# Causal attention over stacked pairs of heads, in one block with its projections

## The edit

The heads now go by pairs (8 pairs for 4 groups). A pair's two heads lie over each other in one stack: rows 0 to 50 and rows 64 to 114, with the padding row and two parts of the maximum directly behind the 48 product rows. The matmuls contract over 48 or 51 rows and alternate between the two halves. The diagonal mask is added by two matmuls of 64 rows in place of one of 128. The stacks are filled by DMAs from the parts in SBUF, 24 of them for each pair and 8 partitions each, and not through DRAM; a pair's transfers are issued two pairs ahead, behind the maxima's transfers of an earlier pair. Projections and attention are one block. The maximum (the shift) is cut in two parts: ScalarE copies it out twice and GpSimd subtracts. Ahead of the loop stand the first pair's 32 maxima and 18 of the second; in the loop each of the pair's 16 steps has two. Sums are copied by ScalarE; even and odd key tiles add up in separate columns and are joined by a matmul with a matrix of zeros and ones.

```diff
-NH = 4
-GROUPS = HEADS // NH
+NH = 2
+PAIRS = HEADS // NH
 PRODUCTS = ((0, 0), (1, 0), (2, 0), (0, 1), (1, 1), (0, 2))
 KPROD = D_C * len(PRODUCTS)
...
-PAD_ROW, MAX_ROW, ROWS = KPROD, 96, 99
+PAD_ROW, MAX_ROW, ROWS = KPROD, KPROD + 1, KPROD + 3
...
-            pool.memset(r.q_all[0:MAX_ROW, :, :], 0.0).then_inc(sem.rows_cleared, 1)
-            pool.memset(r.k_all[:, :, :], 1.0).then_inc(sem.rows_cleared, 1)
+            pool.memset(r.k_rows[:, :], -1.0).then_inc(sem.rows_cleared, 1)
             pool.wait_ge(sem.rows_loaded, 32)
-            pool.tensor_copy(r.k_row[:, :], r.k_row_f[:, :]).then_inc(sem.rows_cast, 1)
+            pool.wait_ge(sem.rows_cleared, 1)
+            pool.tensor_copy(r.k_rows[0:1, :], r.k_row_f[:, :]).then_inc(sem.rows_cast, 1)
...
-def by_dimension(parts, heads):
-    return parts[heads.start * D_C:heads.stop * D_C].rearrange("(h e) t -> e h t", e=D_C)
-def stack_keys(engine, r, sem, i, heads):
-    engine.dma_start(r.k_all[i * D_C:(i + 1) * D_C, heads, :], by_dimension(r.d_k[PRODUCTS[i][1]], heads)
-                     ).then_inc(sem.stack_loaded[min(heads.start, 1)], 16)
-def stack_queries(engine, r, sem, i, heads):
-    engine.dma_start(r.q_all[i * D_C:(i + 1) * D_C, heads, :], by_dimension(r.d_q[PRODUCTS[i][0]], heads)
-                     ).then_inc(sem.stack_loaded[2 + min(heads.start, 1)], 16)
-def causal_projections(nc, r, sem):
+STACKED = 16 * 2 * NH * len(PRODUCTS)
+def stack_keys(engine, r, sem, u, parts):
+    for i, (_, part) in enumerate(PRODUCTS):
+        if part in parts:
+            for a in range(NH):
+                at, head = 64 * a + i * D_C, NH * u + a
+                engine.dma_start(r.k_all[at:at + D_C, u, :], r.k_parts[head * D_C:(head + 1) * D_C, part, :]).then_inc(sem.stacked[u % 4], 16)
+def stack_queries(engine, r, sem, u, parts):
+    for i, (part, _) in enumerate(PRODUCTS):
+        if part in parts:
+            for a in range(NH):
+                at, head = 64 * a + i * D_C, NH * u + a
+                engine.dma_start(r.q_all[at:at + D_C, u, :], r.q_parts[head * D_C:(head + 1) * D_C, part, :]).then_inc(sem.stacked[u % 4], 16)
+def causal_attention(nc, r, sem):
...
+    MAXES = [(qt, kb, a) for qt in range(WTILES) for kb in range(BLOCKS) for a in range(NH)]
+    NM, NSTEP = len(MAXES), TILES
+    NTILE = NSTEP // 2
+    WFIRST = TILES - WTILES
+    LEAD, TURN = 18, 9
+    def maxima_by(g):
+        return min(PAIRS * NM, NM + LEAD + 2 * (g + 1))
+    def max_bank(k):
+        turns = [*maxb, *banks[0:4]] if k < NM else maxb
+        return len(turns), turns[k % len(turns)]
+    def max_keys(qt, kb):
+        return min(BT, (WFIRST + qt + 1) * P - kb * BT)
+    def first_query(kt):
+        return max(FIRST_Q, (kt - WFIRST) * P)
+    def rows(a, n):
+        return slice(64 * a, 64 * a + n)
...
-            for part in range(3):
-                sp.wait_ge(sem.k_part_ready[part], BLOCKS)
-                sp.dma_start(r.d_k[part], r.k_parts[:, part, :]).then_inc(sem.k_stored[part], 16)
-            for i, (_, part) in enumerate(PRODUCTS):
-                sp.wait_ge(sem.k_stored[part], 16)
-                stack_keys(sp, r, sem, i, slice(0, NH))
+            def place_maxima(m):
+                sp.wait_ge(sem.max_cut, m + 1)
+                for a in range(NH):
+                    for i in range(2):
+                        at = 64 * a + MAX_ROW + i
+                        sp.dma_start(r.q_all[at:at + 1, m, :].rearrange("p (q t) -> p q t", t=P),
+                                     r.max_parts[a * WTILES:(a + 1) * WTILES, i, :]).then_inc(sem.max_placed, 16)
+            sp.wait_ge(sem.k_part_ready[0], BLOCKS)
+            stack_keys(sp, r, sem, 0, (0,))
+            sp.wait_ge(sem.q_part_ready, 1)
+            stack_queries(sp, r, sem, 0, (0,))
+            sp.wait_ge(sem.k_part_ready[1], BLOCKS)
+            stack_keys(sp, r, sem, 0, (1,))
+            sp.wait_ge(sem.k_part_ready[2], BLOCKS)
+            sp.wait_ge(sem.q_part_ready, 3)
+            stack_keys(sp, r, sem, 1, range(3))
+            stack_queries(sp, r, sem, 1, range(3))
+            for m in range(PAIRS):
+                place_maxima(m)
+                u = m + 2
+                if u < PAIRS:
+                    if u >= 4:
+                        sp.wait_ge(sem.stacked[u % 4], STACKED)
+                    stack_keys(sp, r, sem, u, range(3))
+                    stack_queries(sp, r, sem, u, range(3))
+            sp.wait_ge(sem.max_placed, 16 * 2 * NH * PAIRS)
+        @block.gpsimd
+        def _(pool):
+            pool.wait_ge(sem.base_loaded, 16)
+            scale_tables(pool, r, sem, 0)
+            for m in range(PAIRS):
+                pool.wait_ge(sem.max_copied, 2 * (m + 1))
+                wait(pool, sem.max_placed, 16 * 2 * NH * m)
+                pool.tensor_tensor(r.max_parts[:, 1, :], r.max_rows[:, :], r.max_parts[:, 0, :], ALU.subtract).then_inc(sem.max_cut, 1)
...
+            def hide(bank, cols, a, way, first):
+                for s in range(2):
+                    mm = pe.matmul(bank[:, cols], r.ident_split[rows(a, 64), s, :], r.causal_bf[rows(a, 64), way, s, first:P], start=False, stop=s == 1,
+                                   skip_group_check=True)
+                return mm
+            def maximum(k):
+                m, (qt, kb, a) = k // NM, MAXES[k % NM]
+                keys = max_keys(qt, kb)
+                deep, bank = max_bank(k)
+                if k % NM == 0:
+                    pe.wait_ge(sem.stacked[m % 4], STACKED * (m // 4 + 1))
+                wait(pe, sem.part_max_done, k - deep + 1 if k < NM or k >= NM + deep else NM)
+                diag = kb == BLOCKS - 1
+                mm = pe.matmul(bank[:, 0:keys], r.q_all[rows(a, MAX_ROW), m, qt * P:(qt + 1) * P], r.k_all[rows(a, MAX_ROW), m, kb * BT:kb * BT + keys],
+                               start=True, stop=not diag, skip_group_check=True)
+                if diag:
+                    mm = hide(bank, slice(keys - P, keys), a, 0, 0)
+                mm.then_inc(sem.max_scored, 1)
+            def turn_maxima(m):
+                pe.wait_ge(sem.max_reduced, m + 1)
+                wait(pe, sem.outputs_taken, m - 1)
+                wait(pe, sem.max_copied, 2 * m)
+                pe.transpose(misc[0:NH * WTILES, 0:P], r.max_c[:, :], r.ident[:, :]).then_inc(sem.max_turned, 1)
+            def weights(g, a):
+                n, kt = divmod(g, NSTEP)
+                q0 = first_query(kt)
+                wait(pe, sem.exp_done, g - 1)
+                bank = banks[2 * (g % 2) + a]
+                diag = kt >= WFIRST
+                mm = pe.matmul(bank[:, q0:BT], r.k_all[rows(a, ROWS), n, kt * P:(kt + 1) * P], r.q_all[rows(a, ROWS), n, q0:BT],
+                               start=True, stop=not diag, skip_group_check=True)
+                if diag:
+                    q1 = (kt - WFIRST + 1) * P
+                    mm = hide(bank, slice(q0, q1), a, 1, P - (q1 - q0))
+                mm.then_inc(sem.weights_scored, 1)
+            def values(j):
+                n, first = j // NTILE, j % NTILE == 0
+                pe.wait_ge(sem.exp_done, 2 * j + 2)
+                if first:
+                    wait(pe, sem.acc_copied, n)
+                for side in range(2):
+                    kt = 2 * (j % NTILE) + side
+                    q0 = first_query(kt)
+                    for a in range(NH):
+                        v0 = (kt * HEADS + n * NH + a) * (D_C + 1)
+                        to = V_COLS * (NH * side + a)
+                        mm = pe.matmul(acc[to:to + V_COLS, q0:BT], r.v_flat[:, v0:v0 + V_COLS], r.weights[:, (2 * j + side) % 4, a, q0:BT],
+                                       start=first, stop=j % NTILE == NTILE - 1, skip_group_check=True)
+                mm.then_inc(sem.valued, 1)
+            def turn_outputs(n):
+                pe.wait_ge(sem.acc_copied, n + 1)
+                wait(pe, sem.max_copied, 2 * min(n + 2, PAIRS))
+                wait(pe, sem.outputs_taken, n)
+                cols = NH * (D_C + 1)
+                for j in range(WTILES):
+                    mm = pe.matmul(misc[:, j * cols:(j + 1) * cols], r.acc_sb[:, j * P:(j + 1) * P], r.sum_parities[:, :], start=True, stop=True,
+                                   skip_group_check=True)
+                mm.then_inc(sem.outputs_turned, 1)
+            pe.wait_ge(sem.k_rest_made, BLOCKS)
+            pe.wait_ge(sem.q_read, 1)
+            pe.wait_ge(sem.vC_copied, 2)
+            for k in range(NM):
+                maximum(k)
+            pe.wait_ge(sem.vC_copied, 4)
+            turn_maxima(0)
+            k = NM
+            def more_maxima(upto):
+                nonlocal k
+                while k < upto:
+                    maximum(k)
+                    k += 1
+            more_maxima(NM + LEAD)
+            for g in range(PAIRS * NSTEP + 2):
+                n, i = divmod(g, NSTEP)
+                if n < PAIRS and i == 0:
+                    pe.wait_ge(sem.max_placed, 16 * 2 * NH * (n + 1))
```

(157 more changed lines are left out.)

225 lines of the change are left out of this document (27 added, 198 removed).

## The computation

```python
x = x + L0_attn(layernorm(x)); x = x + L0_ffn(layernorm(x))
...
def _L1_attn_ref(x, W_qkv, b_qkv, W_o, b_o):      # x: 1 x 2048 x 128
    H, D = 16, 8
    qkv = x @ W_qkv + b_qkv
    q, k, v = jnp.split(qkv, 3, axis=-1)           # each as heads x 2048 x 8
    scores = jnp.einsum('bhqd,bhkd->bhqk', q, k) * D ** -0.5
    scores = jnp.where(tril, scores, -jnp.inf)
    probs = jax.nn.softmax(scores, axis=-1)
    return einsum(probs, v) @ W_o + b_o
...
for i in range(6): x = windowed_attn(shift(x)) + x; x = ffn(shift(x)) + x
```

## Where the time went without the edit

| | value |
|---|---|
| median of 3 runs | 1086.44 us (1077.47 to 1095.84) |
| profiled execution | 1093.07 us; its slowest core spans 1091.3 us |
| PE busy | 895.1 us (82%) |
| VectorE (DVE) busy | 678.4 us (62%) |
| ScalarE (ACT) busy | 546.1 us (50%) |
| first and last exponential of the causal attention start | 321.6 us, 502.1 us |
| the exponentials (L869) | 128 of them, 111.0 us busy, 136.4 us idle before them |
| the reductions for the maxima (L876) | 256 of them, 147.3 us busy |

### Profiler output for the unedited kernel

The page is one execution under the profiler, slowest core; times in us unless marked ns, Lnnn a source line. Parts: engine busy times, 40 slices in busy tenths (PEclk is TensorE's granted clock), DMA queues, the critical chain, the costliest instruction groups (busy, mean ns, idle before and its releaser), DMA issues. The chain is left out here.

```text
span 1091.3 us, 17862 instructions; the slowest of 8 cores (1063.4 to 1091.3 us)
## 1 busy us (share of the span) xinstructions
PE 895.1 (82%) x6139; PEld 495.0 (45%) x6139; DVE 678.4 (62%) x1658; ACT 546.1 (50%) x1525; POOL 261.4 (24%) x252
## 2 busy tenths in 40 slices
PE   1665629874849999997999799989998998997997
PEld 1354203241112323222466556754665566566575
DVE  3996898963947878702665475435544753664663
ACT  2522125640015555575676377526644773673773
POOL 0462670002000000000353045202520550450330
PEclk9887558865559999988999899767887998998998
DMA  4000012015520000000520052005201510510210
GB/s 106 26 1 1 1 39 99 1 62 76 58 22 1 2 1 1 1 2 0 161 60 20 0 161 52 18 0 150 53 16 27 150 32 0 157 41 1 56 34 5
DMA packets 31565, 46.26 MB, mean 42 GB/s; under 512 B 6587, under 2 KB 26980, under 8 KB 30580
## 3 DMA queue, kind: packets, MB, share of 16 engines
q1 hardware_dynamic: 29444, 44.07, 16.6%
q10 hardware_dynamic: 1968, 1.05, 0.5%
q0 software_dynamic: 64, 0.01, 0.0%
HBM read 24.31 MB, written 2.10 MB: 24 GB/s over the span
## 5 line engine op out<-in xcount | busy, mean ns | idle before, releaser
L869 ACT ACTIVATE weights<-psum 128x936 f32<-128x936 f32 (+3 forms) x128 | 111.0, 883 | 136.4 <-PE psum L795 122.5
L876 DVE TENSOR_REDUCE part_max<-psum 128x1 f32<-128x512 f32 (+3 forms) x256 | 147.3, 634 | 51.1 <-PE psum L773 44.0
L1239 ACT ACTIVATE probs<-psum,neg_max,q_scale 128x86 f32<-128x86 f32 (+5 forms) x320 | 129.8, 423 | 42.7 <-DVE neg_max L1318 42.7
L773 PE MATMUL psum<-k_all,q_all 96*128 96x512 bf16 (+3 forms) x256 | 104.2, 433 | 37.9 <-DMA q_all<-query_parts 14.0
L1289 DVE TENSOR_TENSOR products<-psum,tabs 128x464 f32<-128x464 f32 (+5 forms) x192 | 89.5, 526 | 66.7 <-ACT sq_k L1209 46.0
L1153 PE MATMUL psum<-turned_sb,v_win 86*64 86x54 f32 (+5 forms) x1280 | 98.0, 232 | 14.1 <-DVE turned_sb L1335 13.0
L1153 PEld LDWEIGHTS psum<-turned_sb,v_win 86*64 86x64 f32 (+5 forms) x1280 | 85.4, 143 | 49.7 <-DVE turned_sb L1335 42.9
L1335 DVE COPY turned_sb<-psum 86x512 f32<-86x512 f32 (+5 forms) x96 | 57.2, 595 | 65.0 <-PE psum L1140 64.9
L1374 POOL TENSOR_TENSOR probs<-probs,inv_sums 128x344 f32<-128x344 f32 (+5 forms) x96 | 62.3, 651 | 138.5 <-DVE inv_sums L1327 89.4
L1378 POOL MEMSET products<- 128x64 f32 x6 | 0.9, 152 | 393.1 <-POOLq L1860 255.6
L1081 PE MATMUL psum<-ys,w_qk 128*128 128x464 f32 (+5 forms) x192 | 78.4, 535 | 11.3 <-PEq L1402 8.8
(11 more groups left out here) (239 smaller groups left out, 1627.1 us busy)
## 6 DMA issues: line engine op xcount, KB each, us to landing
w_qk<-in_w_qk SPq DMA_DIRECT2D x6, 1024.0 KB
swapped<-products SPq DMA_DIRECT2D x32, 116.0 KB, 2.3
swapped<-products SPq DMA_DIRECT2D x32, 108.0 KB, 2.4
swapped<-products SPq DMA_DIRECT2D x32, 98.0 KB, 2.2
w_v<-in_w_v SPq DMA_DIRECT2D x6, 512.0 KB
wo<-in_w_out SPq DMA_DIRECT2D x6, 512.0 KB
swapped<-products SPq DMA_DIRECT2D x32, 90.5 KB, 2.2
swapped<-products SPq DMA_DIRECT2D x32, 81.5 KB, 2.2
```

The source lines that it names most:

```text
L773: mm = pe.matmul(bank[:, 0:keys], r.q_all[0:MAX_ROW, h, qt * P:(qt + 1) * P], r.k_all[0:MAX_ROW, h, kb * BT:kb * BT + keys], start=True, s ...
L869: act.activation(r.weights[:, i % 4, :, q0:BT], r.pairs[i % 2][:, :, q0:BT], ACT.Exp).then_inc(sem.exp_done, 1)
L876: dve.tensor_reduce(r.part_max[:, a, qt, kb:kb + 1], max_bank(m, i)[1][:, 0:max_keys(qt, kb)], AX.X, ALU.max).then_inc(sem.part_max_done, 1)
L1239: e = act.activation(r.probs[:, n % 3, part, g * kc:(g + 1) * kc], s_ps[part][:, g * kc:(g + 1) * kc], ACT.Exp, bias=r.neg_max[:, n % 2, i ...
```

## Forecast, written ahead of the run

VectorE's reductions were to bound the loop once the halves overlap. From 1086 us, 48 us saved (33 of them by the earlier loop start) less 3 us for late stacks gave 1041 us, 8 times in 10 between 1016 and 1070.

## On the chip

Faster: a run takes 5.3% less time than it did.

The changed kernel took 1024.2 us (median of 4 runs, 1019.6 to 1028.1), beside 1084.45 us for the kernel before in the same comparison: a ratio of 0.9465, with a 95% interval of 0.9425 to 0.9504. That is 60 us less. In some runs the cores of one die are some per cent slower at a lower granted clock; the ratios leave such runs out. The profiled execution's slowest core spans 1025.9 us; it is core 1, and rows without another note are of it.

What follows compares the result with a forecast made beforehand.

Steps and rivals of the forecast that it cites:

- 50 maxima instead of 76 come ahead of the loop: Ahead of the loop: fewer maxima, at 0.6 us each from about 258 us, start the loop about 289 us, 33 us earlier.
- an earlier first reduction: Ahead of the loop: the maxima's reductions were to start from about 258 us, before 260 us.
- The second part: Ahead of the loop: 50 maxima end near 288 us, with the first pair's maxima placed meanwhile, without the 13.4 us wait for stacks.
- matmuls of the two halves of the rows overlap: In the loop: the condition for VectorE's pace, by likeness to four value matmuls in different columns, done in 0.58 us.
- VectorE's reductions then set the pace: In the loop: 103 steps at 1.25 us, 25 without maxima at about 1.15, some 8 us extra; end near 455 us.
- stacks that land late: In the loop: 3 us lost, as 24 issues at 0.65 us take 15.6 us, nearly the 13 steps they have.
- One reading behind that step: In the loop before: 1.42 us a step although an exponential takes 0.95 us, with ScalarE mostly waiting for scores.
- The strongest way to the other side: In the loop: no overlap of halves, small transfers lagging in every pair; 1102 us; slower by over 2% had chance 0.04.

## Afterwards

### Why the prediction was right in its total and wrong in two of its steps

The forecast was 1041 us with a range of 1016 to 1070, faster by over 2%; measured were 1024.2 us. The direction and the range held. Inside, two errors went against each other: the first exponential was to come 33 us earlier and came 69 us earlier, and the loop, forecast 12 us shorter than before, is 12 us longer. That these errors of 36 and 24 us partly cancel is luck, and the total is better than its steps.

**The cause of the outcome.** The first exponential of the causal attention starts 69 us earlier (248 us for 318, median of eight cores), and the loop of the attention gives 12 us back (190.5 for 178.2 us). The 69 us are three pieces: 30 us from the experts' stage, where two GpSimd fills that held VectorE are gone; 11.5 us from a first stack that no longer goes through DRAM; 27 us from fewer maxima ahead of the loop and no second wait for stacks. Runs show the first piece; the other two are read from the traces alone.

**The start: 33 us forecast, 69 measured.** The step that failed was "50 maxima instead of 76 come ahead of the loop ... so the loop starts about 289 us: 33 us earlier": it began the count at the attention, and took the stages ahead of it as unchanged. The stack layout needs no zero rows any more, and with them go 34 us of fills on GpSimd in the experts' stage, ahead of the attention. While the large one ran (124.6 to 152.0 us), VectorE's operation on 8 columns took 32.34 us, for 0.29 us elsewhere. Three runs show the size. With the fills put back into the changed kernel the attention's projections started 21 us later, and the kernel took 1050.1 us. With the stacks of the kernel before narrowed so that it needs no fills they started 31 us earlier. With its fills made by DMA they started 19 us earlier, and the kernel took 1.4% less, about 15 us; there VectorE stood 13.9 us behind SyncE's issues of the two large DMAs and of the loads behind them. The trace before had a GpSimd line 27.4 us long in a stage with VectorE at work, and the diff had the two fills as removed lines.

**The stretch ahead of the loop.** Of the forecast 33 us, 6 were for an earlier first reduction (258 us, for 263.6 on the slowest core) and the rest for 50 maxima in place of 76 and no second wait for stacks. The second part held: 26.8 us, with 51 reductions in 31.3 us. The first measured 11.5 us. TensorE had waited 14.0 us for the first stack of queries, on its way through DRAM; filled straight from SBUF, the stack kept it waiting 0.6 us.

**The pace of the loop.** The forecast was that matmuls of the two halves of the rows overlap and that VectorE's reductions then set the pace, 166 us for the loop (181 us before, on the slowest core) with 3 us more for stacks that land late. The mechanism was right, and one term was mis-sized: the late stacks cost 20 us. With the maxima's transfers given to GpSimd, so that SyncE issues the stacks ahead without waiting for a maximum, the loop took 170.8 us, near the 169 forecast, and the kernel 1009.4 us. The forecast had one cause of the lateness, a pair's 24 transfers issued one by one at 0.65 us each in nearly all the time that there is (0.62 measured). It missed that SyncE also stands 74 us waiting for maxima before it may issue, and that longer stops of TensorE come with stretches at the lower clock, 1.2 GHz: 12.0 us of stops, but 20 us of loop. The loop ran at 0.89 of the full clock on average, and at 0.95 without the stops. That reductions are what the loop waits for was seen by shortening them: 154.8 us for 170.8, at a clock of 0.97 for 0.95.

One reading behind that step was too generous. ScalarE's 122.5 us of waits for scores in the kernel before contain one of 66.5 us ahead of the first exponential, so that 56.0 us were left to win in the loop; in the changed kernel it waits 60.5 us there. The loop is also longer because it holds 206 of the 256 reductions, for 180 before.

**The strongest way to the other side** was that the halves would not overlap. They do, with starts within 0.04 us of each other. But that danger was priced too low: 1102 us, from 13 us of doubled matmuls for the diagonal mask and 36 us of late stacks, with no loss of clock in it (its loop of 184 us is also 3 us more than the 181 that the forecast used elsewhere). With all these matmuls in one half the kernel took 1154.6 us, its loop 317.9 us with the granted clock at 0.50 throughout. The kernel before with 49 and 52 rows in place of 96 and 99, still one matmul at a time, fell to the same 0.50 and took 1181.2 us, and with 96 and 99 rows and no GpSimd fills it kept 0.98. So the narrow stacks alone made the kernel 8% slower, even with the earlier start that came with them; in the changed kernel, putting the two heads in two halves and alternating them is what keeps the clock at 0.89. What overlap would be worth at an unchanged clock was not measured.

**The remaining 6 us** lie behind the last exponential, in stages that the change hardly touches, and are not explained.

### What to carry to other kernels

Read the removed lines of a diff for what they held up elsewhere: here one GpSimd fill of 27.4 us held VectorE for its whole length, and an operation that took a hundred times its usual time beside it was the mark (32.34 us for 0.29). When matmuls get fewer rows, look at the granted clock before counting the columns; two halves of the rows used in turn kept it at 0.89 here, one half alone left it at 0.50. When transfers are issued one by one by the engine that also waits for results, count its waits with its issues, and let another engine send what depends on results.

### What was not expected of the hardware

- Matmuls over 49 and 52 rows, one at a time, left the clock at 0.50 for a loop of 307.2 us in which TensorE was busy for 306.94 us; the same columns over 96 and 99 rows ran at 0.98, and matmuls over 49 and 51 rows alternating between the halves at 0.89. Why the rows matter, no run shows.
- A GpSimd fill of 27.42 us held a VectorE operation on 8 columns until 0.04 us after its end. When two fills followed each other without a wait the operation stood through both (119.72 to 152.06 us); with a wait between two fills of 13.8 us each it got in between them (13.60 us, then 10.94 us for the next of its kind).
- One DMA of 0.77 MB from 48 rows of 512 columns to 16 heads, issued right behind one of 3.3 MB, kept SyncE in its issue for 45.50 us.
